# Preactivation convolution with attention: logits from split operands, one buffer of probabilities, x added by an accumulating DMA

## The diff under test

The logits' operands are split into high and low parts (`ph`, `pl` of the pooled tokens; `wah`, `wal` of the weights), and three matmuls of the reduced type take the place of one in float32. ScalarE makes the high part of each pooled tile and VectorE the low part. The probabilities (`ag`) have one buffer instead of two: they are loaded for column t+1 after the combination of t, ahead of the load of x. VectorE writes projection plus bias into `res`; x is then added to `res` in SBUF by an accumulating DMA that GpSimd issues, and the store follows a step later. GpSimd no longer loads x into `res` nor adds the bias. The unrolled loop body has 54 steps instead of 60. Cut to its core:

```diff
-        wa = sb("wa", [P, 2, NA])
+        wah = sb("wah", [P, 2, NA], F32R)
+        wal = sb("wal", [P, 2, NA], F32R)
-        agvg = sb("agvg", [P, 2 * NG * (C + GR * PF)])
+        agvg = sb("agvg", [P, NG * (2 * C + GR * PF)])
-        pooled = sb("pooled", [P, 2, 2, P])
+        ph = sb("ph", [P, 2, 2, P], F32R)
+        pl = sb("pl", [P, 2, 2, P], F32R)
+        pooled = sb("pooled", [P, 2, P])
...
             def load_x(t):
                 k = ring(t, 2)
                 wait(sp, s_lo, lin(t, 1, -1))
                 for a in range(2):
+                    if a == 1:
+                        wait(sp, s_as, lin(t, 16, -32))
...
             def load_probs(t):
-                k = ring(t, 2)
-
-                if isinstance(t, int):
-                    wait(sp, s_c, 4 * (t - 1))
-                wait(sp, s_as, lin(t, 16, 16))
+                wait(sp, s_c, lin(t, 4))
                 for n in range(GT + 1):
...
                 if present(t + 1):
                     move_v(sp, t + 1, 0, NG // 2)
+                    load_probs(t + 1)
                 if present(t + 5) and not (isinstance(t, int) and t + 5 < 2):
                     load_x(t + 5)
-                if present(t + 2):
-                    load_probs(t + 2)
...
-            def bias_res(t):
-                k = ring(t, 2)
-                n = 1 if isinstance(t, int) and t == 0 else 2
-                wait(pool, s_rl[k], res_dmas(t))
-                tile = res[:, k, :, (2 - n) * C:].rearrange("p h (w c) -> p h w c", c=C)
-                nc.gpsimd.tensor_tensor(tile, tile, pb[:].unsqueeze(1).unsqueeze(1).broadcast_to([P, 2, n, C]),
-                                        ALU.add).then_inc(s_rb, 1)
...
+            def add_x(t):
+                k = ring(t, 2)
...
+                    pool.dma_start(res[:, k], columns(x, t), accum_op=ALU.add).then_inc(s_rl[k], 16)
...
             def step(t):
-                if present(t):
-                    load_res(t)
+                if present(t + -2):
+                    wait(pool, s_rl[ring(t, 2)], res_dmas(t + -2))
                 if present(t + 4):
                     less_mean(t + 4)
+                if present(t + -2):
+                    store_res(t + -2)
+                if present(t + -1):
+                    wait(pool, s_ra, lin(t, 2))
                 if present(t + 5):
                     sum_slab(t + 5)
                 if present(t + 6):
                     load_slab(t + 6)
                 if present(t + -1):
-                    wait(pool, s_ra, lin(t, 2))
-                if present(t):
-                    bias_res(t)
-                if present(t + -1):
-                    store_res(t + -1)
+                    add_x(t + -1)
...
                 for n in range(2):
-                    for a in range(2):
-                        last = nc.tensor.matmul(psl[:, n, 0:NA // 2], pooled[:, k, a],
-                                                wa[:, a, n * (NA // 2):(n + 1) * (NA // 2)],
-                                                start=(a == 0), stop=(a == 1))
+                    terms = [(p_part, w_part, a) for a in range(2)
+                             for p_part, w_part in ((pl, wah), (ph, wal), (ph, wah))]
+                    for m, (p_part, w_part, a) in enumerate(terms):
+                        last = nc.tensor.matmul(psl[:, n, 0:NA // 2], p_part[:, k, a],
+                                                w_part[:, a, n * (NA // 2):(n + 1) * (NA // 2)],
+                                                start=(m == 0), stop=(m == len(terms) - 1))
...
+                wait(act, s_pu, lin(t, 1, 1))
+                nc.scalar.activation(ph[:, k], pooled[:], ACT.Copy).then_inc(s_ph, 1)
...
+            def pooled_lo(t):
+                k = ring(t, 2)
+                wait(dve, s_ph, lin(t, 1, 1))
+                nc.vector.tensor_tensor(pl[:, k], pooled[:], ph[:, k].bitcast(F32), ALU.subtract).then_inc(s_pl, 1)
...
-                wait(dve, s_rb, lin(t, 1, 1))
+                if not (isinstance(t, int) and t < 2):
+                    wait(dve, s_rs[k], res_dmas(t + -2))
                 wait(dve, s_pj, lin(t, 2, h + 1))
                 tile = res[:, k, h, (2 - n) * C:].rearrange("p (w c) -> p w c", c=C)
-                nc.vector.tensor_tensor(tile, psp[:, 2 - n:], tile, ALU.add).then_inc(s_ra, 1)
+                nc.vector.tensor_tensor(tile, psp[:, 2 - n:], pb[:].unsqueeze(1).broadcast_to([P, n, C]),
+                                        ALU.add).then_inc(s_ra, 1)
```

More of the change, by code:

```diff
@@ L17 @@
 AHEAD = 6
-BODY = 60
+BODY = 54
 PF = 3 * HEADS
@@ L32 @@
 KJ_AT = (1, 2, 0)
-W_DMAS = 6
+W_DMAS = 5
 ZEROED = 7
@@ L84, in run @@
 def run(eng, step):
-    for t in range(-AHEAD, 2):
+    for t in range(-AHEAD, 3):
         step(t)
-    with eng.Fori(0, 120 // BODY) as i:
+    with eng.Fori(0, 108 // BODY) as i:
         for c in range(BODY):
-            step(At(i, 2 + c))
-    for t in range(122, 130):
+            step(At(i, 3 + c))
+    for t in range(111, 131):
         step(t)
-    with eng.Fori(0, 120 // BODY) as i:
+    with eng.Fori(0, 108 // BODY) as i:
         for c in range(BODY):
-            step(At(i, 130 + c))
-    for t in range(250, NT + 1):
+            step(At(i, 131 + c))
+    for t in range(239, NT + 1):
         step(t)
@@ L126, in build @@
         xl = sb("xl", [P, 2, 4, 2 * P + 2], F32R)
-        vtok = sb("vtok", [P, 3, Q, C])
-        agvg = sb("agvg", [P, 2 * NG * (C + GR * PF)])
+        vtokx = sb("vtok", [P, STAT_W * C])
+        agvg = sb("agvg", [P, NG * (2 * C + GR * PF)])
         tl = sb("tl", [P, 2, NA])
@@ L134, in build @@
         res = sb("res", [P, 2, 2, 2 * C])
-        pooled = sb("pooled", [P, 2, 2, P])
+        ph = sb("ph", [P, 2, 2, P], F32R)
+        pl = sb("pl", [P, 2, 2, P], F32R)
+        pooled = sb("pooled", [P, 2, P])
         y3 = sb("y3", [P, 2, 2, 3, YR])
         vg = agvg[:, 0:2 * NG * C].rearrange("p (k g c) -> p k g c", k=2, g=NG)
-        ag = agvg[:, 2 * NG * C:].rearrange("p (k g r f) -> p k g r f", k=2, g=NG, r=GR)
-        xt = [agvg[:, k * STAT_W * C:(k + 1) * STAT_W * C].rearrange("p (w c) -> p w c", c=C) for k in range(2)]
-        wvt = vtok[:].rearrange("p k q c -> p (k q c)")[:, 0:2 * Q * C].rearrange(
+        ag = agvg[:, 2 * NG * C:].rearrange("p (g r f) -> p g r f", g=NG, r=GR)
+        vtok = vtokx[:, 0:3 * Q * C].rearrange("p (k q c) -> p k q c", k=3, q=Q)
+        xt = [a[:, 0:STAT_W * C].rearrange("p (w c) -> p w c", c=C) for a in (agvg, vtokx)]
+        wvt = vtokx[:, 0:2 * Q * C].rearrange(
             "p (a i j c) -> p a i j c", a=2, i=3, j=3)
+        wat = y3[:].rearrange("p k a j r -> p (k a j r)")[:, 0:2 * NA].rearrange("p (a f) -> p a f", a=2)
         avgm = half[:].rearrange("p q f -> p (q f)")[:, 0:P]
@@ L168, in build @@
         s_wl = sem("s_conv_weights_lo")
+        s_w3 = sem("s_logit_weights")
+        s_wah = sem("s_logit_weights_hi")
+        s_wal = sem("s_logit_weights_lo")
         s_zero = sem("s_zeroed")
@@ L190, in build @@
         s_pu = sem("s_pooled_evacuated")
+        s_ph = sem("s_pooled_hi")
+        s_pl = sem("s_pooled_lo")
         s_l = sem("s_logits")
@@ L194, in build @@
         s_as = sem("s_probs_stored")
-        s_ag = [sem("s_ag0"), sem("s_ag1")]
+        s_ag = sem("s_ag")
         s_c = sem("s_combined")
@@ L199, in build @@
         s_rl = [sem("s_res_loaded0"), sem("s_res_loaded1")]
-        s_rb = sem("s_res_biased")
         s_ra = sem("s_res_added")
@@ L243, in stat_tiles @@
                         sp.wait_ge(s_bn, 2 * i - 1 + k)
+                    elif k == 1:
+                        sp.wait_ge(s_wh, 1)
+                        sp.wait_ge(s_wl, 1)
                     n = i % (W // STAT_W)
@@ L250, in _ @@
             stat_tiles(0)
-            sp.dma_start(wa[:], attn_wt.rearrange("(a p) f -> p a f", p=P)).then_inc(s_w, 16)
+            sp.dma_start(wat, attn_wt.rearrange("(a p) f -> p a f", p=P)).then_inc(s_w3, 16)
             sp.dma_start(wp[:], proj_wt.rearrange("(a p) o -> p a o", p=P)).then_inc(s_w, 16)
@@ L286, in load_probs @@
                     src = bass.AP(scr.tensor, at, [[NF, Q], [GT * NA, NG], [1, (hi - lo) * PF]])
-                    dst = ag[Q * n:Q * (n + 1), k, :, lo:hi].rearrange("p g r f -> p g (r f)")
-                    sp.dma_start(dst, src).then_inc(s_ag[k], 16)
+                    dst = ag[Q * n:Q * (n + 1), :, lo:hi].rearrange("p g r f -> p g (r f)")
+                    sp.dma_start(dst, src).then_inc(s_ag, 16)
             load_x(0)
@@ L310, in step @@
                     move_v(sp, t + 1, 0, NG // 2)
+                    load_probs(t + 1)
                 if present(t + 5) and not (isinstance(t, int) and t + 5 < 2):
                     load_x(t + 5)
-                if present(t + 2):
-                    load_probs(t + 2)
+                elif present(t + 2):
+                    wait(sp, s_as, lin(t, 16, 48))
             run(sp, step)
@@ L320, in _ @@
             nc.gpsimd.memset(tlf[:, 0:2 * NS], 0.0).then_inc(s_zero, 1)
```

(69 more changed lines are left out.)

## What the kernel has to compute

```python
g = group_norm(x)                        # 32 groups of 8 channels
pooled = mean of g over 2x2 pixels       # 128 x 128 tokens, 256 channels
a = softmax((pooled @ attn_w.T + attn_b) * 32 ** -0.5)
                                         # per token 8 heads x 9 p x 9 q, over q
v = unfold(g, 3x3, stride 2) @ conv_w    # per token and q: 256 x 256
o[n, l, p] = sum_q a[n, l, p, q] * v[n, l, q]
y = fold(o)                              # overlapping 3x3 patches, summed
out = x + y @ proj_w.T + proj_b
```

## The kernel as it stood

| | |
|---|---|
| median of 3 runs | 4828.46 us |
| the profiled execution | 4829.09 us, span 4827.5 us |
| busy, share of the span | TensorE 89%, its weight load 74%, VectorE 87%, ScalarE 34%, GpSimd 50% |
| granted TensorE clock, mean | 0.997 |
| share of the chain of waits | TensorE 77%, VectorE 13%, DMA 5% |
| GpSimd, from 2000 to 2400 us, mean of one | mean subtraction 1979 ns, bias addition 2516 ns, slab sums 1273 and 1573 ns, a DMA issue 722 to 731 ns |
| VectorE, from 2000 to 2400 us, mean of one | low part of x 3654 ns, maximum into quart 308 ns, addition into quart 1874 ns |
| DMA | 1180.41 MB, mean 245 GB/s |
| from 600 to 2600 us | TensorE busy 1978.31 us, VectorE 1765.29 us, DMA share 0.85, 241 GB/s |

### One profiled run, no edit

The page is one execution under the profiler, slowest core; times in us unless marked ns, Lnnn a source line. Parts: engine busy times, 40 slices in busy tenths (PEclk is TensorE's granted clock), DMA queues, the critical chain, the costliest instruction groups (busy, mean ns, idle before and its releaser), DMA issues.

```text
span 4827.5 us, 149590 instructions
## 1 busy us (share of the span) xinstructions
PE 4295.0 (89%) x56848; PEld 3586.0 (74%) x56848; DVE 4199.2 (87%) x6996; ACT 1629.6 (34%) x3334; POOL 2392.1 (50%) x1807
## 2 busy tenths in 40 slices
PE   0001999999999999999999999999999999999998
PEld 0001788888888888888888888888888888888886
DVE  7988788888888998888898888889888888888995
ACT  0000333333333333333333333333333333333332
POOL 0001455555555555555555555555555555555553
PEclk9999999999999999999999999999999999999999
DMA  9794888888888888888888888888888888888885
GB/s 362 304 356 180 231 245 240 241 241 240 243 241 234 243 240 240 241 244 238 242 240 242 237 240 243 237 240 242 240 242 236 241 240 241 240 246 235 242 241 170
DMA packets 1000848, 1180.41 MB, mean 245 GB/s; under 512 B 416580, under 2 KB 863944, under 8 KB 995784
## 3 DMA queue, kind: packets, MB, share of 16 engines
q1 hardware_dynamic: 715400, 607.59, 42.1%
q0 software_dynamic: 110656, 402.70, 25.4%
q10 hardware_dynamic: 174080, 160.50, 14.5%
HBM read 627.02 MB, written 220.18 MB: 175 GB/s over the span
## 4 chain that ended last, share of the span: by engine, by line
PE 77%; DVE 13%; DMA 5%; issue 4%; ACT 1%; DVEq 0%; SPq 0%; ACTq 0%; POOL 0%
PE psv L426 30%; PE psc L468 19%; PE psp L479 16%; PE psl L452 10%; DMA agvg<-in_x 4%; DVE xl L662 3%; DVE y L713 2%; DVE res L612 2%; PE psx L488 1%; DVE slab L612 1%; DVE tl L681 1%; DVE tl L670 1%; DVE res L721 1%; DVE slab L619 1%; ACT vtok L558 0%
## 5 line engine op out<-in xcount | busy, mean ns | idle before, releaser
L426 PE MATMUL psv<-wvh,xl 128*128 128x256 f32 (+1 forms) x3072 | 1158.5, 377 | 24.8 <-ACT vtok L558 23.3
L468 PE MATMUL psc<-agvg 126*32 126x78 f32 x40960 | 1115.0, 252 | 37.0 <-issue 20.1
L468 PEld LDWEIGHTS psc<-agvg 126*32 126x32 f32 x40960 | 987.8, 112 | 193.9 <-issue 117.1
L369 POOL TENSOR_TENSOR res<-res,pb 128x1024 f32<-128x1024 f32 (+1 forms) x256 | 637.9, 2492 | 879.8 <-DVE res L721 871.1
L426 PE MATMUL psv<-wvh,xh 128*128 128x256 f32 (+1 forms) x3072 | 1037.3, 338 | 0.0
L426 PE MATMUL psv<-wvl,xh 128*128 128x256 f32 (+1 forms) x3072 | 1037.0, 338 | 0.0
L479 PE MATMUL psp<-wp,y 128*128 128x256 f32 x4096 | 995.0, 386 | 4.2 <-DVE res L721 4.0
L662 DVE TENSOR_TENSOR xl<-xraw,xh 128x1024 fp32r<-128x1024 f32 x256 | 937.2, 3661 | 4.5 <-ACT xh L547 4.5
L479 PEld LDWEIGHTS psp<-wp,y 128*128 128x128 f32 x4096 | 737.1, 189 | 130.4 <-issue 48.9
L362 POOL DMA_DIRECT2D res<-in_x x254 | 183.5, 722 | 1027.9 <-DMA out_y<-res 1004.5
L426 PEld LDWEIGHTS psv<-wvh,xl 128*128 128x128 f32 x3072 | 579.7, 189 | 147.8 <-ACT vtok L558 67.2
(11 more groups left out here) (70 smaller groups left out, 4433.7 us busy)
## 6 DMA issues: line engine op xcount, KB each, us to landing
agvg<-in_x SPq DMA_DIRECT2D x32, 4096.0 KB, 12.7
slab<-in_x POOLq DMA_DIRECT2D x256, 512.0 KB, 6.7
xraw<-in_x SPq DMA_DIRECT2D x512, 256.0 KB, 5.5
res<-in_x POOLq DMA_DIRECT2D x254, 512.0 KB, 7.1
out_y<-res POOLq DMA_DIRECT2D x254, 512.0 KB
agvg<-vtok ACTq DMA_DIRECT2D x1024, 126.0 KB
agvg<-vtok SPq DMA_DIRECT2D x1024, 126.0 KB
scr_probs<-tl SPq DMA_DIRECT2D x256, 324.0 KB
```

The costliest lines, as they stand in the source:

```text
L369: nc.gpsimd.tensor_tensor(tile, tile, pb[:].unsqueeze(1).unsqueeze(1).broadcast_to([P, 2, n, C]), ALU.add).then_inc(s_rb, 1)
L426: last = nc.tensor.matmul(psv[:, bank, at * C:(at + n) * C], x_part[:, k, 2 * a + row, first:first + P], w_part[:, a, ki, kj].rearrange("p ...
L468: last = nc.tensor.matmul(psc[part, s % 2, n // 4, 3 * GR * (g - g0):3 * GR * (g - g0 + 1)], vg[0:KP, k, g, n * HD:(n + 1) * HD], probs[:, n],
```

## Expected

TensorE was taken to bound the kernel: 4828 us less 97 us for the logits gives 4731, plus some 20 us for SyncE's loop 4751. Forecast 4750 us, range 4715 to 4990.

## On the chip

Change in run time: +17.0%.

The changed kernel takes 5650.74 us (median of 4 runs, 5623.04 to 5681.44) against 4829.28 us before: 1.170 times as long, 95% interval 1.164 to 1.176. That is 821 us more. The profiled execution took 5623.04 us, with a span of 5620.6 us and a mean granted clock of 0.937, against 0.997 before.

The account below looks back on a forecast made before the run.

Parts of the forecast that it names:

- TensorE bounds the kernel before: Where the change acts, a step is one chain of matmuls with two short VectorE pieces; TensorE holds 77% of the chain.
- The logits fall from 2.18 to about 1.8 us: Logits on TensorE: eight matmul passes of 2.18 us become twelve of about 0.15 us, 0.38 us less a step.
- the 97 us: Gain claimed from the faster logits on TensorE: 0.38 us less a step in 256 steps, 4828 to 4731 us.
- GpSimd's lost bias addition gives VectorE about 2 us a step back: GpSimd loses a 2.5 us addition; up to 2 us of VectorE time return, more than paying for the new subtraction.
- SyncE's v moves and loads stand between the last copy of v and the next combination: SyncE issuing 7.5 and 6.0 us, landing 2 us, 0.9 us ahead: 16.4 us against TensorE's 16.25; charged some 20 us.
- the 2 us: Estimated time for the DMAs to land in SyncE's loop of 16.4 us, before the next combination.
- The strongest way to slower: GpSimd waits for the accumulating DMA; if it lands in 10.3 us, a step is 17.3 us, the time about 5010 us.
- the 9.2 us: Longest landing of the accumulating DMA with which GpSimd's loop, 7.0 us of other work, still fits.

## Afterwards

### Why the prediction was wrong

The main cause of the 821 us is the single buffer of probabilities, with the place that it gives to their loads. With everything else of the change in place and two buffers (the low part of the logit weights left out) the kernel took 4884 us, 55 us more than before; with one buffer it takes 5651 us, 766 us more again. With two buffers the probabilities of a step were loaded a step ahead. With one, the loads for a step can start only after the combination of the step before, and SyncE issues them behind its store of later probabilities and its v moves; so issuing (7.6 and 7.1 us), landing and all that delays a DMA stand in the chain of every step. The rest of the change then decides how dear that is: one buffer costs 225 us in the kernel before, 393 us beside the split logits, 531 us beside the accumulating DMA and 766 us beside both.

Point by point:

- *TensorE bounds the kernel before.* Right: 77% of the chain, and 0.2 us of idle time a step.
- *The logits fall from 2.18 to about 1.8 us.* Right: the twelve passes took 1.78 us. But the 97 us were not had even alone: with the logits split and nothing else changed the kernel took 33 us less, since TensorE's busy time fell by 69 us and it then waited more for ScalarE's copies of v (60 us in all, 23 us before).
- *GpSimd's lost bias addition gives VectorE about 2 us a step back.* Right: with the residual part alone, which takes that addition away, VectorE's busy time fell from 4199 to 3627 us, 2.2 us a step. In the changed kernel it is 3731 us in spite of the new subtraction; the addition into quart fell from 1643 to 724 ns on average and the low part of x from 3661 to 1326 ns. The Trainium skill, page "SBUF — State Buffer", section "Who interferes with whom", says that a VectorE instruction with two inputs in SBUF and a GpSimd instruction that reads SBUF contend for a shared port, and that this is an exclusive lock; the trace agrees, an addition of 0.3 us taking 2.39 us beside GpSimd's 2.5 us bias addition. None of this shortened the kernel: with the residual part alone it took 80 us more.
- *SyncE's v moves and loads stand between the last copy of v and the next combination and make a loop of 16.4 us against a step of 16.25 us, worth 20 us.* This is the step that failed: the loop was named and its term was far too small, 20 us against 766 us for the buffer. (By its own figures, 0.15 us in 256 steps, it was 38 us.) Three things were left out. The sum began at the last copy of v, but SyncE stores other probabilities first and waits for the end of VectorE's softmax, so the loop runs through VectorE too; with that store moved behind the loads the kernel took 5458 us, 193 us less, although the move brought a wait for the store's landing of its own. The terms were those of one step before: the prediction took 7.5 and 6.0 us to issue and 2 us to land, and the changed kernel took 7.6 and 7.1 us, and 3.2 and 1.7 us to land in the two steps of the chain shown with the result; no row stood behind the 2 us. And a chain with no slack turns every delay into TensorE's idle time, 2.9 us a step, which no estimate of 0.15 us over the step allows for.
- *The strongest way to slower is the accumulating DMA in GpSimd's loop, 5010 us.* The side was right, the mechanism not. With the residual part alone the accumulation landed 8.8 us after its issue (median), inside the 9.2 us that the prediction allowed, GpSimd still had 2 us to spare in a step, and the kernel took 4906 us. In the changed kernel GpSimd has 0% of the chain. What the accumulation does cost is time of the DMA engines, 1.6 us of all 16 for 512 KB, and SyncE's v moves took 0.9 us longer to issue beside it: with a plain copy in its place the changed kernel took 5338 us, 313 us less.
- *The granted clock.* Not thought of. As a mean it fell from 1.00 to 0.93 (600 to 4600 us). Over the kernels run it falls as TensorE's idle time ahead of the combination grows: 0.997 with 37 us of it (the kernel before), 0.991 with 248 us (one buffer alone), 0.979 with 412 us (one buffer and split logits), 0.937 with 667 us (the changed kernel). One stop of 4.17 us in the changed kernel is followed by about 3 us at 0.50, the lower of the two levels (1.2 and not 2.4 GHz), and there the eight passes of a projection take 2.97 us, 1.99 us in another step at 1.00 (TensorE's timeline, then one stretch with the columns of the stretches from 600 to 4600 us):

```profile
2617.42 1.99 PE L485 MATMUL psp<-wp,y 128*128 128x256 f32 x8
...
2689.15 2.48 PE L474 MATMUL psc<-agvg 126*32 126x78 f32 x71 [4.17 <-issue]
2691.56 2.97 PE L485 MATMUL psp<-wp,y 128*128 128x256 f32 x8
```

```profile
2691.00:2692.00 1.00, 1.00 (x21) 0.78 (x14) 0.30 (x2) 0.00 (x0) 0.00 (x0) 0.50 0.99 306
```

  TensorE was busy for 17.1 us a step where 16.7 less the 0.4 us of the logits were due, 0.8 us more, or about 200 us in the whole kernel. That most of this is the clock fits these rows, but no run held the clock.

The account of a step closes: 2.7 us more idle time and 0.4 us more busy time make the 3.1 us between 16.92 and 20.03 us, and 256 times 3.11 us is 796 us, against 793 us between the two profiled spans. The profiled execution of the changed kernel is 28 us below its median.

Three things stay open. No run kept one buffer and put its loads at another place of SyncE's order, so the price of the buffer and the price of the place are not separated; that SyncE waited for the buffer to come free for only 46 us between 1500 and 3000 us, in 26 of 76 steps, and 176 us for the softmax, points to the place. Why the split logits cost 135 to 214 us beside one buffer, and give 22 to 33 us beside two, was not isolated; they add work to ScalarE and to VectorE ahead of the end of the softmax, which lies in the loop. And more than half of TensorE's idle time ahead of the combination, 106 of 183 us between 1500 and 3000 us, falls mostly inside a combination, where nothing in the record releases it (below).

### What to carry to other kernels

Before a double buffer is given up, write the loop that then closes, from the consumer's end through every instruction ahead of the load in its issuing engine's order, and every wait in that order, back to the consumer; here a loop reckoned at 0.15 us over the step cost hundreds of us. Count the issuing of DMAs as an engine's busy time: the page leaves it out, and here SyncE issued for some 14.6 us of a step of 16.9 us before the change. Measure parts together as well as one by one: the accumulating DMA and its new order cost 80 us with two buffers and 386 us with one.

### What the runs showed of the hardware

Issuing DMAs was not cheap. Five v moves of about 126 KB took SyncE 6.8 us and fourteen loads of up to 25 KB 6.1 us. In the changed kernel these were 7.6 and 7.1 us; with a plain copy in place of the accumulation the v moves were back at 6.8 us, the loads were not. The Trainium skill, page "DMA: Bandwidth & Descriptors", section "Issuing engines are not separate DMA queues", says that DMAs of all issuing engines run on the same 16 engines, and that a second issuing engine saves only the sequencer's time, which is usually small beside the DMA itself. The trace agrees on the first, as a slower transfer from GpSimd lengthened the issuing of SyncE's v moves; it does not on the second, since SyncE spent 14.7 us of a step of 19.84 us on issuing these nineteen DMAs, and that issuing has 26% of the chain.

An accumulating DMA of 512 KB from DRAM into SBUF took 1.6 us more of all 16 engines than a plain copy, in 130 packets more (143936 - 110656 over 256), and GpSimd needed 1.25 us to issue it in place of 0.72 us.

TensorE stops in the middle of a combination with no releaser in the record. In the changed kernel, its own timeline (start us, us, line, count, and in brackets the idle time ahead) has:

```profile
2610.62 3.35 PE L474 MATMUL psc<-agvg 126*32 126x78 f32 x128 [0.62 <-DMA agvg<-scr_probs]
2616.52 0.97 PE L474 MATMUL psc<-agvg 126*32 126x78 f32 x32 [2.55 <-issue]
```

128 and 32 are the 160 passes of one combination, and VectorE had freed the PSUM bank at 2613.96 us. Other steps stop after 106, 150 or 89 of the 160, where no wait stands. In this one a transfer of the queue for instructions starts between 2613 and 2614 us and occupies an engine for 1.7 us, while GpSimd's queue holds most of the DMA time (queue, packets, MB, share of 16 engines, 2611.5 to 2616.5 us):

```profile
q0 software_dynamic: 349, 0.87, 86.5%
...
q8 instruction: 1, 0.02, 2.2%
```

This would fit TensorE waiting for its instructions, and with the plain copy in place of the addition such stops were as long (99 us between 1500 and 3000 us, against 106). No experiment here took the cause away, so it is not shown; with two buffers and all else of the change they were 20 us in the same stretch.
